# Attention train of a decoder layer: scores moved from three to five steps behind the queries, evictions and weighting reordered on VectorE

## The edit

Scores come five steps behind the queries and values six, so the position units of five pairs are made before the first scores. The odd units in front use the score banks as a second pair of PSUM banks. VectorE, and no longer ScalarE, evicts the queries of the first five pairs. The stored units have four buffers instead of three and are fetched three or four units later instead of one; the W1 and W2 loads are issued at unit 16 instead of 9. In the steady step VectorE evicts the first turned head behind the first maximum and the second one behind the weighting of the first head; TensorE turns the second head behind a unit of positions.

```diff
 NC = T // CH
 COLS = DH + 2
 RING = 35
-QUERIES = 5
+QUERIES = 7
+KEPT = 4
 TERMS_AT = 1160
 J = 120
 NPOS = T + J - 1
...
         hid_head = cut(UNITS - 2, GT)
         at[0] = here
         hqv = cut(2, GT)
-        full = cut(3, 2, 2 * REACH)
+        full = cut(KEPT, 2, 2 * REACH)
         rel = cut(3, HALVES, 2, 2 * J)
         keys_used = hk[:, 0, :, :, :].rearrange("p a b j -> p (a b j)")
         W3_s = keys_used[:, 0:UNITS * C].rearrange("p (i c) -> p i c", i=UNITS)
...
         qT_ready = sem("qT_ready")
         hq_ps = sem("hq_ps")
         hq_ev = sem("hq_ev")
+        hq_early = sem("hq_early")
+        hqv_early = sem("hqv_early")
+        gate_ready = sem("gate_ready")
+        rden_ready = sem("rden_ready")
+        rden_gated = sem("rden_gated")
         hqv_ready = sem("hqv_ready")
         full_ps = sem("full_ps")
         full_ev = sem("full_ev")
-        full_stored = [sem(f"full_stored{i}") for i in range(3)]
+        full_stored = [sem(f"full_stored{i}") for i in range(KEPT)]
         rel_landed = [[sem(f"rel_landed{i}_{h}") for h in range(HALVES)] for i in range(3)]
         rel_masked = sem("rel_masked")
         summed = sem("summed")
...
 
         NU = NG * XH
         NP = NU // 2
-        SCORES, VALUES = 3, 4
+        SCORES, VALUES = 5, 6
         STEPS = NP + VALUES
         HALF = PAIRS - 1 + VALUES
 
         POST_AT = {HALF + 1: (0, 1, 2), HALF + 2: (3, 4, 6), HALF + 3: (7, 8, 9), HALF + 4: (10,)}
         Z3_AT = HALF + 5
         ROUTE_STAGES_AT = {Z3_AT + 1: (0, 1, 2, 3, 4, 5, 6), Z3_AT + 2: (7, 8, 9, 10, 11, 12)}
+        GATES_AT = 3
         EARLY_UPS = {NP + SCORES - 1: (0, 1), NP + SCORES: (2,)}
         UP_EARLY = 3
         POST_BESIDE = {3: (0, 1), 4: (2,), 5: (3,), 8: (7, 8), 9: (9,), 10: (10,)}
...
         Z3_BESIDE = 12
         DOWN_AT = ((4, 0), (5, 0), (6, 0), (7, 0))
         DOWN_FIRST = 8
-        LOAD_UP_AT, LOAD_DOWN_AT = 9, 25
+        LOAD_UP_AT, LOAD_DOWN_AT = 16, 25
+        FETCH_BEHIND = [3 if v < 6 else 4 for v in range(NP * HALVES)]
 
 
         PIECES = []
...
         def pair(m):
 
             return (2 * m, 2 * m + 1)
+
+        def full_banks(u):
+
+            return (S_BANK, S_BANK + 1) if u % HALVES and u < HALVES * SCORES else FULL_BANKS
 
         def stored_rows(u):
 
...
 
                 sp.wait_ge(full_ev, 2 * u + 2)
                 sp.dma_start(stored_rows(u).rearrange("(i n) -> i n", i=T),
-                             full[:, u % 3, :, :].rearrange("p k n -> p (k n)")).then_inc(full_stored[u % 3], 16)
+                             full[:, u % KEPT, :, :].rearrange("p k n -> p (k n)")).then_inc(full_stored[u % KEPT], 16)
 
             def fetch_skewed(u):
 
                 m, half = u // HALVES, u % HALVES
-                sp.wait_ge(full_stored[u % 3], 16 * (u // 3 + 1))
+                sp.wait_ge(full_stored[u % KEPT], 16 * (u // KEPT + 1))
                 if m >= 3:
                     sp.wait_ge(summed, 2 * (m - 3) + 2)
                 for q in range(T // IQ):
...
                     load_up()
                 if u == LOAD_DOWN_AT:
                     load_down()
-                if u:
-                    fetch_skewed(u - 1)
-            fetch_skewed(NP * HALVES - 1)
+                for v in range(u):
+                    if v + FETCH_BEHIND[v] == u:
+                        fetch_skewed(v)
+            for v in range(NP * HALVES):
+                if v + FETCH_BEHIND[v] >= NP * HALVES:
+                    fetch_skewed(v)
             for g in range(NG):
                 sp.wait_ge(pwT_ready, g + 1)
                 sp.dma_start(pw_rows[g, :, :].rearrange("e (b t) -> (e b) t", b=GB), pwT[:, :]).then_inc(ld["pw"], 16)
...
             def full_out(u):
 
                 act.wait_ge(full_ps, u + 1)
-                if u >= 3:
-                    act.wait_ge(full_stored[u % 3], 16 * (u // 3))
+                if u >= KEPT:
+                    act.wait_ge(full_stored[u % KEPT], 16 * (u // KEPT))
                 for k in range(2):
-                    nc.scalar.activation(full[:, u % 3, k, :], ps[:, FULL_BANKS[k], 0:2 * REACH],
+                    nc.scalar.activation(full[:, u % KEPT, k, :], ps[:, full_banks(u)[k], 0:2 * REACH],
                                          ACT.Copy).then_inc(full_ev, 1)
 
             def gates_out():
...
 
             act.wait_ge(small_ready, 1)
             queries_out(0)
-            hq_out(0)
             queries_out(1)
             for s in range(STEPS):
                 if 1 <= s <= NP:
...
                     full_out(HALVES * s)
                 if SCORES <= s < NP + SCORES:
                     exponentials(2 * (s - SCORES) + 1)
-                if s + 1 < NP:
+                if SCORES <= s + 1 < NP:
                     hq_out(s + 1)
-                if s == 0:
+                if s == GATES_AT:
                     gates_out()
                 if s == Z3_AT:
                     z3_out(0)
...
                 nc.vector.tensor_reduce(nmax[:, GB * k:GB * k + GB], pbuf[:, k % 4, :, :],
                                         AX, ALU.max, negate=True).then_inc(max_ready, 1)
 
-            def denominators(k):
+            def queries_early(m):
+
+                dve.wait_ge(hq_ps, m + 1)
+                if m >= 2:
+                    dve.wait_ge(full_ps, HALVES * (m - 1))
+                nc.vector.tensor_scalar(hqv[:, m % 2, :], ps[:, HQ_BANK, :], SCALE, small[:, 3:4],
+                                        ALU.mult, ALU.add).then_inc(hqv_early, 1)
+                nc.vector.tensor_scalar(hqu[:, m % QUERIES, :], ps[:, HQ_BANK, :], SCALE, small[:, 1:2],
+                                        ALU.mult, ALU.add).then_inc(hq_early, 1)
+
+            def weigh(k):
+
+                g, n = k // XH, k % XH
                 dve.wait_ge(p_ready, k + 1)
-                own(nc.vector.reciprocal(rden[:, k % 2, :], rsum[:, GB * k:GB * k + GB]))
-
-            def gate_over_denominator(k):
-                g, n = k // XH, k % XH
-                settle()
-                own(nc.vector.tensor_tensor(rden[:, k % 2, :], rden[:, k % 2, :],
-                                            gate[:, g * GB:(g + 1) * GB, n], ALU.mult))
-
-            def scale_rows(k):
-                settle()
+                if k == 0:
+                    dve.wait_ge(gate_ready, 1)
+                nc.vector.reciprocal(rden[:, k % 2, :], rsum[:, GB * k:GB * k + GB]).then_inc(rden_ready, 1)
+                dve.wait_ge(rden_ready, k + 1)
+                nc.vector.tensor_tensor(rden[:, k % 2, :], rden[:, k % 2, :], gate[:, g * GB:(g + 1) * GB, n],
+                                        ALU.mult).then_inc(rden_gated, 1)
+                dve.wait_ge(rden_gated, k + 1)
                 nc.vector.tensor_tensor(pbuf[:, k % 4, :, :], pbuf[:, k % 4, :, :],
                                         rden[:, k % 2, :].unsqueeze(2).to_broadcast([128, GB, J]),
                                         ALU.mult).then_inc(p_scaled, 1)
...
                                         ps[:, Y_BANK, :].rearrange("p (b c) -> p b c", b=GB),
                                         ALU.add).then_inc(y_ready, 1)
 
+            queries_early(0)
             for s in range(STEPS):
-                if SCORES <= s < NP + SCORES:
-                    for k in pair(s - SCORES):
+                if s + 1 < SCORES:
+                    queries_early(s + 1)
+                if s == GATES_AT:
+                    dve.wait_ge(gate_t, 1)
+                    nc.vector.tensor_scalar(gate[:, :, :], gate[:, :, :], 0.5, 0.5, ALU.mult,
+                                            ALU.add).then_inc(gate_ready, 1)
+                for i in range(2):
+                    k, turned = 2 * (s - SCORES) + i, 2 * (s - VALUES) + i
+                    if SCORES <= s < NP + SCORES:
                         with_positions(k)
                         maximum(k)
-                if s >= VALUES:
-                    for k in pair(s - VALUES):
-                        turned_out(k)
+                        if i:
+                            weigh(k - 1)
+                    if s >= VALUES:
+                        turned_out(turned)
                 if SCORES <= s < NP + SCORES:
-                    if s == SCORES:
-                        dve.wait_ge(gate_t, 1)
-                        own(nc.vector.tensor_scalar(gate[:, :, :], gate[:, :, :], 0.5, 0.5, ALU.mult, ALU.add))
-                    for k in pair(s - SCORES):
-                        denominators(k)
-                        gate_over_denominator(k)
-                        scale_rows(k)
+                    weigh(k)
                 if s == HALF:
                     attended(0)
                 for stage in POST_AT.get(s, ()):
...
 
             def hq_project(pair):
                 g, p = pair // PAIRS, pair % PAIRS
-                if pair:
-                    pe.wait_ge(hq_ev, pair)
+                if 0 < pair <= SCORES:
+                    pe.wait_ge(hq_early, pair)
+                elif pair:
```

(27 more changed lines are left out.)

## The program it belongs to

```python
hq = (q @ Wq).reshape(Bq, Lq, D_K, N_HEADS)
hk = (k @ Wk).reshape(Bq, Lk, D_K, N_HEADS)
hv = (v @ Wv).reshape(Bq, Lk, D_V, N_HEADS)
attn = jnp.einsum('bidn,bjdn->bijn', hq, hk)
idx = Lq - 1 - jnp.arange(Lq)[:, None] + jnp.arange(Lk)[None, :]
b_full = jnp.einsum('bidn,jdn->bijn', hq, head_r)
attn = attn + jnp.take_along_axis(b_full, idx[None, :, :, None], axis=2)
attn = attn + jnp.einsum('bjdn,d->bjn', hk, ub_w)[:, None, :, :]
attn = attn + d_full[idx][None]
attn = jax.nn.softmax(where(mask, -INF, attn / sqrt(D_MODEL)), axis=2)
out = jnp.einsum('bijn,bjdn->bidn', attn, hv) * sigmoid(q @ head_w)[:, :, None, :]
out = out.reshape(Bq, Lq, D_V * N_HEADS) @ Wo + residual
```

## The kernel as it stood

| | us |
|---|---|
| time, median of 2 (lowest to highest) | 346.84 (344.38 to 349.3) |
| profiled execution, its own time | 344.71 |
| its span | 342.7 |
| PE / DVE / ACT / POOL busy | 285.1 / 242.7 / 176.6 / 152.3 |
| first positions of the train start | 118.75 |
| first addition of positions (L1128) starts | 132.30 |
| first addition behind the W3 loads starts | 227.14 |
| last step's addition starts | 251.95 |
| granted TensorE clock, 160 to 220 / 220 to 230 / 230 to 240 | 1.00 / 0.76 / 0.72 |

### Profiler output for the unedited kernel

One profiled execution on the slowest core, in us unless ns is written; L12 is line 12 of the kernel. 1 busy time (PEld: TensorE's weight loads), 2 busy tenths in 40 slices (PEclk: granted clock), 3 DMA queues, 4 the chain that ended last, 5 costly groups with the idle time before them and its releaser, 6 DMA issues.

```text
span 342.7 us, 7247 instructions
## 1 busy us (share of the span) xinstructions
PE 285.1 (83%) x2516; PEld 196.0 (57%) x2516; DVE 242.7 (71%) x930; ACT 176.6 (52%) x516; POOL 152.3 (44%) x143
## 2 busy tenths in 40 slices
PE   3985778999997567999889998627759998999997
PEld 1873346654566344776567666416646535964487
DVE  5499999999995504787888999747995666424411
ACT  3287345585552277876788766544543246033310
POOL 3058998979820505513454323064300269106800
PEclk9998989999999899899999999967998999899999
DMA  7820000000000047788766552385100840039001
GB/s 225 246 64 0 2 0 3 1 0 1 0 3 0 2 134 210 200 229 232 203 160 173 157 152 67 104 223 159 24 2 2 235 105 0 0 90 261 21 0 33
DMA packets 29284, 31.87 MB, mean 93 GB/s; under 512 B 6656, under 2 KB 21440, under 8 KB 29248
## 3 DMA queue, kind: packets, MB, share of 16 engines
q1 hardware_dynamic: 28960, 31.34, 33.2%
q10 hardware_dynamic: 288, 0.07, 0.1%
HBM read 20.94 MB, written 10.45 MB: 92 GB/s over the span
## 4 chain that ended last, share of the span: by engine, by line
PE 39%; DVE 30%; SPq 9%; issue 7%; ACT 6%; POOL 5%; DMA 3%; DVEq 0%; POOLq 0%; ACTq 0%
PE ps L1572 8%; PE ps L1555 5%; PE ps L1557 5%; PE ps L1521 5%; DVE ps L1035 5%; PE ps L1352 4%; DVE ps L1038 4%; DVE region L1128 4%; DVE ps L1027 4%; SPq L464 4%; DVE region L1044 3%; SPq L444 3%; DVE region L1158 2%; PE ps L1496 2%; POOL region L636 2%
## 5 line engine op out<-in xcount | busy, mean ns | idle before, releaser
L618 POOL TENSOR_TENSOR region<-region,maskadd 128x480 f32<-128x480 f32 x32 | 43.8, 1371 | 72.9 <-DMA region<-rel_rows 72.9
L829 ACT ACTIVATE region<-region,nmax 128x120 f32<-128x120 f32 x128 | 48.8, 384 | 34.0 <-DVE nmax L1135 34.0
L1521 PE MATMUL ps<-hvo,region 120*128 120x128 f32 x256 | 35.5, 296 | 20.6 <-DVE region L1158 20.6
L1521 PEld LDWEIGHTS ps<-hvo,region 120*128 120x128 f32 x256 | 32.4, 205 | 31.3 <-DVE region L1158 31.0
L1128 DVE TENSOR_TENSOR region<-ps,region 128x480 f32<-128x480 f32 x32 | 20.9, 652 | 27.6 <-POOL region L618 22.0
L1259 DVE TENSOR_TENSOR region<-hk,ps 128x512 f32<-128x512 f32 x28 | 19.2, 686 | 28.3 <-ACT hk L841 28.3
L636 POOL TENSOR_TENSOR region<-region,hvo 128x512 f32<-128x512 f32 x22 | 27.2, 1277 | 18.9 <-DMA hvo<-pw_rows 18.0
L841 ACT ACTIVATE hk<-ps 128x512 f32<-128x512 f32 x28 | 16.7, 596 | 35.0 <-PE ps L1557 35.0
L1035 DVE TENSOR_REDUCE ps<-ps 128x8 f32<-128x96 f32 x128 | 33.1, 259 | 0.0
L1481 PE MATMUL ps<-hr,region 64*32 64x151 f32 x1024 | 25.6, 307 | 8.3 <-ACT region L817 8.2
L1038 DVE TENSOR_TENSOR ps<-region,ps 128x80 f32<-128x80 f32 x128 | 30.7, 240 | 0.4 <-POOL region L541 0.3
(11 more groups left out here) (168 smaller groups left out, 562.2 us busy)
## 6 DMA issues: line engine op xcount, KB each, us to landing
rel_rows<-region SPq DMA_DIRECT2D x32, 302.0 KB, 2.6
region<-rel_rows SPq DMA_DIRECT2D x128, 60.0 KB, 2.2
hvo<-pw_rows SPq DMA_DIRECT2D x8, 256.0 KB, 4.6
region<-in_W SPq DMA_DIRECT2D x2, 512.0 KB, 4.5
hvo<-pw_rows SPq DMA_DIRECT2D x4, 224.0 KB, 4.5
hvo<-pw_rows SPq DMA_DIRECT2D x4, 192.0 KB, 4.1
hvo<-pw_rows SPq DMA_DIRECT2D x4, 160.0 KB, 4.3
xs<-in_x SPq DMA_DIRECT2D x2, 256.0 KB, 3.6
```

Source lines behind the costliest of these rows:

```text
L618: nc.gpsimd.tensor_tensor(rel[:, m % 3, half, :, :].rearrange("p k (j b) -> p k j b", b=2), rel[:, m % 3, half, :, :].rearrange("p k (j b) ...
L829: ins = nc.scalar.activation(pbuf[:, k % 4, b, :], pbuf[:, k % 4, b, :], ACT.Exp, bias=nmax[:, c:c + 1], accum_out=rsum[:, c:c + 1])
L1521: ins = nc.tensor.matmul(ps[:, Y_BANK, bl * C:(bl + 1) * C], pT[:, k % 4, bl, :], hvo[:, g * GB + bl, q, place * C:(place + 1) * C], start ...
```

## Forecast, written ahead of the run

The prediction took a loop of waits, with no engine full, to set the period. It summed 344.7 + 10 (steps with positions) + 2.5 (front) - 5.5 (W3 gap and low clock) to 352 us, between 341 and 360.

## On the chip

Change in run time: +3.1%.

The changed kernel takes 355.34 us (median of 11, 351.68 to 357.94) against 347.08 us (median of 10, 340.92 to 349.3) of the kernel before. The ratio is 1.031, with a 95% interval of 1.0235 to 1.0385. The profiled execution takes 354.11 us, 9.40 more than the one of before.

What follows compares the result with a forecast made beforehand.

Steps and rivals of the forecast that it cites:

- The loop: Steady train: second eviction and second half of the values start later, behind the first head's weighing; about 0.75 us more per period, 7.85.
- GpSimd stretching the gate product on the loop: Steady train: gate product, stretched to 1.17 us while GpSimd adds masks, now lies on the loop; 8.1 us period on average.
- The front: Before the first scores: ten units instead of six made and stored, four fetches of 0.45 us between stores; 2.5 us later.
- The gap at the W3 loads: Behind the train: the 8 us gap before 227.14 shrinks to about 4, and with it the low clock; minus 5.5 us.
- the train: The steps with positions: ten of them cost 10 us, the five without them about nothing.
- The rival way: Early first eviction and second bank pair keep TensorE fed; period 7.1 or 6.8, W3 gap goes, about 339 us; faster 0.21.

## Review

### Why the prediction was right, and which of its terms were off

The main cause is the place of the weighing in VectorE's program. In the changed kernel VectorE weighs the first head (0.98 us) before it evicts the second turned head; half of the value matmuls wait for that eviction, and in TensorE's program order the next positions and scores wait for the values. The addition of positions waits for the scores, and the weighing for the maxima behind the addition, so the circle is closed and every steady step pays. With only the weighing put behind the second eviction again in the changed kernel, the period fell from 7.78 to 6.79 us and the time from 355.34 to 348.6 us, 6.7 of the 8.3 us. A part of that, 0.30 us a period, is a gain over the 7.09 us of the kernel before, which the rest of the new order makes. With the new order alone put into the kernel before, the period rose from 7.09 to 7.78 us and the time from 347.25 to 352.78 us. TensorE's own work in four steps was the same with the weighing ahead and behind, 26.05 and 26.06 us.

The deeper front is the second cause. The changed kernel with the old order of evicting and turning took 351.63 us, 4.4 more than the kernel before, at the old period of 7.09 us. By medians order and depth alone cost 5.5 and 4.4 us, and together 8.3; by the ratios 2.3 and 2.0%, and together 3.1%. The intervals of the two, 0.7 to 3.8% and 0.8 to 3.3%, are too wide to say which is the larger by itself, or whether they simply add.

Point by point:

- **The loop: 0.75 us more per period, 7.85, since the second eviction and half of the values come behind the weighing.** Right in mechanism and size. The second half of the values was expected 5.0 us behind the first addition and started 4.83 behind it (169.29 to 174.12); the period is 7.78.
- **GpSimd stretching the gate product on the loop, so 8.1 on average, and 10 us over ten steps.** The mechanism is right, its share was oversized. Of the eight steps between 145.06 and 208.18 us of the span after, one was hit: the first head's product took 1.07 us instead of 0.17, and that step 8.67 us instead of 7.78. This is 0.11 us a step, where 0.25 was taken. With six buffers for stored units it happened twice, with products of 0.55 and 1.03 us in steps of 8.16 and 8.64. The ten steps put at 10 us measured 5.2 us over the nine behind the first addition; these also no longer hold a 0.9 us wait from the W1 and W2 loads, and the tenth runs into the W3 loads.
- **The front: 2.5 us later.** Too small: the first addition came 5.6 us later. The estimate took the issue of stores and fetches by SyncE for the limit and left out how long they take to land once both are in flight. The store of the sixth unit, issued at 130.21 behind the first fetches, landed 4.66 us later, at 134.87; the median store lands in 2.8 us. About 0.9 of the 5.6 us is the first scores, which took 2.07 us at a granted clock of 0.50 (1.2 GHz), after TensorE had been idle for 2.88 us; they took 1.16 us before, and also in the changed kernel with the old order, where TensorE had been idle for 2.66 us and the first addition came 4.1 us later. With six buffers the wait moved to the fetch of one unit, which had landed 5.5 us behind its first issue: the way from the first positions to the first addition became 1.3 to 1.9 us shorter, but the kernel no faster (355.41 us).
- **The gap at the W3 loads: minus 5.5 us, as it would shrink from 8 us to about 4 and the low clock with it.** This term failed. VectorE's wait there did shrink, from 5.90 to 3.01 us, and the step that holds it from 13.52 to 10.64, but the six steps around it took 54.31 us against 54.53: nothing came back. The step behind the gap took 10.22 us against 9.44, though its granted clock was 0.67 against 0.56, and one more took 10.40. In both VectorE went on to the next addition without a wait, and several of its operations were held while GpSimd added masks: four gate products, two scalings and two normalisations. Against their usual 0.17, 0.66 and 1.11 us these add up to 5.7 us in the six steps, where three held products add up to 2.7 before. The difference is the same 3 us that the shorter wait gave. Both steps also hold a normalisation of the first group of batches; the kernel before has the two in its six steps as well, the first ahead of the gap (at 211.14, now at 225.51). This balance is read from the timelines; no run tried it by itself.

VectorE's timeline after in the step of 10.22 us:

```profile
222.13 0.57 DVE L1170 TENSOR_TENSOR rden<-rden,gate 128x4 f32<-128x4 f32 x1
...
224.19 0.71 DVE L1170 TENSOR_TENSOR rden<-rden,gate 128x4 f32<-128x4 f32 x1
...
225.51 2.16 DVE L943 TENSOR_SCALAR qn<-qn,mv,rs 128x128 f32<-128x128 f32 x4
...
229.04 0.65 DVE L1142 TENSOR_TENSOR region<-ps,region 128x480 f32<-128x480 f32 x1
```

VectorE's timeline in the step of 10.40 us, and GpSimd's masks there:

```profile
240.10 1.72 DVE L1173 TENSOR_TENSOR region<-region,rden 128x480 f32<-128x480 f32 x1
...
243.05 1.73 DVE L1173 TENSOR_TENSOR region<-region,rden 128x480 f32<-128x480 f32 x1
244.70 2.10 DVE L943 TENSOR_SCALAR qn<-xs,mv,rs 128x128 f32<-128x128 f32 x4
246.72 0.64 DVE L1142 TENSOR_TENSOR region<-ps,region 128x480 f32<-128x480 f32 x1
```

```profile
237.46 8.49 POOL L633 TENSOR_TENSOR region<-region,maskadd 128x480 f32<-128x480 f32 x6
```

The two scalings took 1.7 us each where 0.66 is usual, while GpSimd added masks back to back, and the normalisation came behind them, ahead of the next addition.

So the sum of 352 us came near 355.34 in part by luck, because its errors opposed each other: the train was priced 5 us too high, the front 3 too low, and the return at the W3 loads 5 too high. What was no luck is the loop that sets the period. The rival way, a period of 6.8 us with TensorE fed, is what the new order gives when the second eviction is not behind the weighing; whether the early first eviction or the new place of the second turn makes it was not separated. It won 0.30 us a period, within the 0.5 us of TensorE's waiting that the prediction took for the most that an order can win. Even then the kernel was not shown faster than before: at 6.79 us it took 348.6 us (ratio 1.0145, 1.0052 to 1.0239). In its profile 9.6 us were won against the changed kernel in nine steps and 5.8 taken back behind them, where SyncE's 14.9 us of W3 issues hold the next fetches and VectorE waits 7.00 us instead of 3.01.

### What to carry to other kernels

In a train of steps on in-order engines, write down the loop that closes from one step to the next and look at what each new order puts inside it: 0.98 us of VectorE work ahead of an eviction cost 0.99 us per step against the same work behind it, though VectorE had idle time in every step. When a loop becomes faster, look for the queue with a fixed length behind it (here SyncE's issues of W3), which can take a part back: 5.8 of 9.6 us here. Do not count on the same queue to return what a slower loop costs: neither the changed kernel nor the new order alone won anything in those six steps (54.31 and 55.82 us, against 54.53). A deeper pipeline has to be filled first, and its filling is priced by landing times under load, not by issue times.

### What the hardware showed

A VectorE operation on two SBUF operands was held while GpSimd worked: in the kernel before the gate product, started at 186.82, ended at 187.99, next to a GpSimd mask addition of 186.64 to 187.97, and took 1.17 us instead of 0.17. In the changed kernel one of 148.36 to 149.43 ended as closely behind a mask addition of 148.10 to 149.41. The additions of positions, which read one operand from PSUM, and the maxima never stretched (642 to 659 ns and 652 to 654 ns in all 32 cases of the changed kernel). The Trainium skill, page "SBUF — State Buffer", section "SBUF: two separate sides", describes an exclusive lock on a port pair that VectorE and GpSimd share, taken by a VectorE operation with two SBUF inputs against a GpSimd operation that reads SBUF, where the later one waits for the whole of the other. The trace agrees: both products ended 0.02 us behind the mask addition.
